# Second attention pass as two row-tiled products, with value products for two key steps at a time

## The edit

The scores of a step are no longer split by head but by a tile of 512 queries; one tile holds both heads. Each head's second pass is two accumulated products: one of 64 rows (the same rows and layout as the first pass, now shared with it) and one of 34 rows (the third parts and the two rows of maxima). The heads lie in rows 0 and 64 on. Six probability buffers replace four, of the same size in f1 (in f2 a buffer holds 1024 values where it held 512). The value products come in every even step, for the two steps before. The rows that had to be filled with zeros are gone.

```diff
-    MAIN, REST, ROWS, MAXIMA = (0, 64), (64, 32), ((0, 98), (0, 128)), (96, 0)
+    ROWS, MAXIMA = (0, 64), 2 * DH
+    NQ = query_tokens // G
+    NPB = 6
...
-        probs = [sb(f"probs{i}", [P, query_tokens]) for i in range(4)]
+        probs = [sb(f"probs{i}", [P, 2, G]) for i in range(NPB)]
...
-        score = [ps(f"score{i}", [P, query_tokens]) for i in range(2)]
+        score = [ps(f"score{i}", [P, 2, G]) for i in range(2)]
...
+        def tiles(u, k):
+            return range((u * KT + k) * NQ, (u * KT + k + 1) * NQ)
...
-            return [(qs[i][0:32, 1].bitcast(F32), 0.0), (ks[i][0:32, 1].bitcast(F32), 0.0), (ks[i][0:2, 1], 1.0), (ks[i][96:98, 0], 1.0)]
+            return [(ks[i][row + MAXIMA:row + MAXIMA + 2, 1], 1.0) for row in ROWS]
...
             for i in range(2, NB):
+                pool.wait_ge(va_ready, i)
                 set_rows(i)
...
-                for h in range(2):
-                    n = u * KT + k
-                    act.wait_ge(score_made, 2 * n + h + 1)
-                    if n >= 2:
-                        act.wait_ge(pv_done, n - 1)
-                    nc.scalar.activation(probs[(2 * k + h) % 4][:, :], score[h][:, :], ACT.Exp,
+                for n in tiles(u, k):
+                    act.wait_ge(score_made, n + 1)
+                    if n >= NPB:
+                        act.wait_ge(pv_done, (n - NPB) // NQ + 1)
+                    nc.scalar.activation(probs[n % NPB][:, :, :], score[n % 2][:, :, :], ACT.Exp,
...
-            def second_pass(u, k, h):
-                n = u * KT + k
-                rows = slice(*ROWS[h])
...
-                if n:
-                    pe.wait_ge(exp_done, 2 * (n - 1) + h + 1)
-                for q in range(0, query_tokens, G):
-                    mm = nc.tensor.matmul(score[h][:, q:q + G], ks[u % NB][rows, h, k * P:(k + 1) * P],
-                                          qs[u % NB][rows, h, q:q + G], start=True, stop=True)
+            def second_pass(u, k, n):
+                queries = slice(n % NQ * G, (n % NQ + 1) * G)
...
+                if n >= 2:
+                    pe.wait_ge(exp_done, n - 1)
+                for part, count in enumerate((4 * DH, 2 * DH + 2)):
+                    for h in range(2):
+                        rows = slice(ROWS[h], ROWS[h] + count)
+                        mm = nc.tensor.matmul(score[n % 2][:, h], ks[u % NB][rows, part, k * P:(k + 1) * P],
+                                              qs[u % NB][rows, part, queries], start=part == 0, stop=part == 1)
                 mm.then_inc(score_made, 1)
...
-                    second_pass(u, k, 0)
-                    second_pass(u, k, 1)
+                    for n in tiles(u, k):
+                        second_pass(u, k, n)
                     for x in ahead[2:]:
                         first_pass(x)
-                    if k:
-                        products(u, k - 1)
-                    elif u:
-                        products(u - 1, KT - 1)
+                    if k % 2 == 0 and (u or k):
+                        for of in ((u, k - 2), (u, k - 1)) if k else ((u - 1, KT - 2), (u - 1, KT - 1)):
+                            products(*of)
...
-            products(units - 1, KT - 1)
+            for k in (KT - 2, KT - 1):
+                products(units - 1, k)
```

More of the change, by code:

```diff
@@ L1046, in load @@
                 if u >= NB:
-                    sp.wait_ge(score_made, (u - NB + 1) * 2 * KT)
+                    sp.wait_ge(score_made, (u - NB + 1) * KT * NQ)
                 q, k, at = qs[u % NB], ks[u % NB], u % NB
@@ L1050, in load @@
                     of_q, of_k = qk_d[0, 2 * u + h, :, :, 0:query_tokens], qk_d[1, 2 * u + h]
-                    sp.dma_start(k[MAIN[h]:MAIN[h] + 64, h], of_k[0:2].rearrange("(o b) d t -> o (b d) t", o=1).broadcast_to([2, 2 * DH, T])
+                    sp.dma_start(k[ROWS[h]:ROWS[h] + 64, 0], of_k[0:2].rearrange("(o b) d t -> o (b d) t", o=1).broadcast_to([2, 2 * DH, T])
                                  ).then_inc(loaded[at], 16)
                     for part in range(2):
-                        sp.dma_start(q[MAIN[h] + 32 * part:MAIN[h] + 32 * part + 32, h],
+                        sp.dma_start(q[ROWS[h] + 32 * part:ROWS[h] + 32 * part + 32, 0],
                                      of_q[part:part + 1].broadcast_to([2, DH, query_tokens])).then_inc(loaded[at], 16)
@@ L1069, in max_rows @@
                     for h in range(2):
-                        at = MAXIMA[h] + part
-                        sp.dma_start(qs[u % NB][at:at + 1, h], neg[h * QT:(h + 1) * QT, part]).then_inc(rows_in[u % NB], 16)
+                        at = ROWS[h] + MAXIMA + part
+                        sp.dma_start(qs[u % NB][at:at + 1, 1], neg[h * QT:(h + 1) * QT, part]).then_inc(rows_in[u % NB], 16)
             def store(b):
@@ L1132, in load_rest @@
                 if u >= NB:
-                    pool.wait_ge(score_made, (u - NB + 1) * 2 * KT)
+                    pool.wait_ge(score_made, (u - NB + 1) * KT * NQ)
                 q, k, at = qs[u % NB], ks[u % NB], u % NB
@@ L1136, in load_rest @@
                     of_q, of_k = qk_d[0, 2 * u + h, :, :, 0:query_tokens], qk_d[1, 2 * u + h]
-                    pool.dma_start(q[REST[h]:REST[h] + 32, h], of_q[0:3:2]).then_inc(rest_in[at], 16)
+                    pool.dma_start(q[ROWS[h]:ROWS[h] + 32, 1], of_q[0:3:2]).then_inc(rest_in[at], 16)
                     for r, part in enumerate((2, 0)):
-                        pool.dma_start(k[REST[h] + r * DH:REST[h] + (r + 1) * DH, h], of_k[part]).then_inc(rest_in[at], 16)
+                        pool.dma_start(k[ROWS[h] + r * DH:ROWS[h] + (r + 1) * DH, 1], of_k[part]).then_inc(rest_in[at], 16)
             load_rest(0)
@@ L1284, in first_pass @@
                     if u < NB:
-                        pe.wait_ge(rows_set[u], 4)
+                        pe.wait_ge(rows_set[u], 2)
                     pe.wait_ge(loaded[u % NB], (u // NB + 1) * 6 * 16)
                 free(x)
-                rows = slice(MAIN[h], MAIN[h] + 4 * DH)
-                nc.tensor.matmul(bank(x)[:, :], qs[u % NB][rows, h, p * P:(p + 1) * P], ks[u % NB][rows, h, half * G:(half + 1) * G],
+                rows = slice(ROWS[h], ROWS[h] + 4 * DH)
+                nc.tensor.matmul(bank(x)[:, :], qs[u % NB][rows, 0, p * P:(p + 1) * P], ks[u % NB][rows, 0, half * G:(half + 1) * G],
                                  start=True, stop=True).then_inc(ring_made, 1)
@@ L1297, in turn_maxima @@
                 nc.tensor.transpose(bank(x)[0:2 * QT, 0:P], mx[:, :], ident[:, :]).then_inc(ring_made, 1)
-            def second_pass(u, k, h):
-                n = u * KT + k
-                rows = slice(*ROWS[h])
-                if k == 0 and h == 0:
+            def second_pass(u, k, n):
+                queries = slice(n % NQ * G, (n % NQ + 1) * G)
+                if k == 0 and n % NQ == 0:
                     pe.wait_ge(rest_in[u % NB], (u // NB + 1) * 6 * 16)
                     pe.wait_ge(rows_in[u % NB], (u // NB + 1) * 64)
-                if n:
-                    pe.wait_ge(exp_done, 2 * (n - 1) + h + 1)
-                for q in range(0, query_tokens, G):
-                    mm = nc.tensor.matmul(score[h][:, q:q + G], ks[u % NB][rows, h, k * P:(k + 1) * P],
-                                          qs[u % NB][rows, h, q:q + G], start=True, stop=True)
+                if n >= 2:
[5 more added lines that the diff above has]
+                                              qs[u % NB][rows, part, queries], start=part == 0, stop=part == 1)
                 mm.then_inc(score_made, 1)
             def products(u, k):
-                pe.wait_ge(exp_done, (u * KT + k) * 2 + 2)
+                pe.wait_ge(exp_done, (u * KT + k + 1) * NQ)
                 if k == 0:
@@ L1322, in products @@
                     h, q = s // 2, s % 2
-                    mm = nc.tensor.matmul(acc[32 * s:32 * s + 32, :], va[u % NB][:, k, h, :],
-                                          probs[(2 * k + h) % 4][:, q * HQ:(q + 1) * HQ],
+                    n, at = tiles(u, k)[q * HQ // G], q * HQ % G
+                    mm = nc.tensor.matmul(acc[32 * s:32 * s + 32, :], va[u % NB][:, k, h, :], probs[n % NPB][:, h, at:at + HQ],
                                           start=k == 0, stop=k == KT - 1)
```

## What the kernel has to compute

```python
q = (src @ Wq).reshape(Bb, Tt, H, DH).transpose(0, 2, 1, 3)      # H = 16 heads, DH = 16
k = (src @ Wk_c @ Wk).reshape(Bb, Tt, H, DH).transpose(0, 2, 1, 3)
v = (src @ Wv_c @ Wv).reshape(Bb, Tt, H, DH).transpose(0, 2, 1, 3)
q = _apply_rope(q, sin, cos)
k = _apply_rope(k, sin, cos)
attn = jnp.einsum('bhqd,bhkd->bhqk', q, k) / np.sqrt(DH).astype(np.float32)
attn = jax.nn.softmax(attn, axis=-1)
sa = jnp.einsum('bhqk,bhkd->bhqd', attn, v)
```

## Where the time went without the edit

| | |
|---|---|
| timed runs, median | 2333.47 us |
| profiled execution: own time and span, slowest core (core 0) | 2372.3 us (the records run over the whole execution; there is no separate time) |
| its spans, cores 0 to 3 | 2357.3 to 2372.3 us, mean granted clock 0.875 to 0.885 |
| its spans, cores 4 to 7 | 2315.8 to 2325.1 us, mean granted clock 0.915 to 0.916 |
| PE busy on core 0 | 2044.9 us (86%) |
| DVE busy on core 0 | 1560.5 us (66%) |
| ACT busy on core 0 | 1017.2 us (43%) |

### Profiler output for the unedited kernel

One profiled execution on the slowest core, in us unless ns is written; L12 is line 12 of the kernel. 1 busy time (PEld: TensorE's weight loads), 2 busy tenths in 40 slices (PEclk: granted clock), 3 DMA queues, 4 the chain that ended last, 5 costly groups with the idle time before them and its releaser, 6 DMA issues. The chain is left out here.

```text
span 2372.3 us, 31646 instructions; the slowest of 8 cores (2315.8 to 2372.3 us)
## 1 busy us (share of the span) xinstructions
PE 2044.9 (86%) x11010; PEld 1227.8 (52%) x11010; DVE 1560.5 (66%) x3292; ACT 1017.2 (43%) x1550; POOL 805.9 (34%) x892
## 2 busy tenths in 40 slices
PE   6999948999999999999564999999938999537968
PEld 5898821222222222222553898989837777412246
DVE  5887637888899999995473454444427776435633
ACT  3444514666676777777341222222222221115720
POOL 3457864223221111100153233333326542056310
PEclk8888856888899999999786999999959999758979
DMA  4014542112211211200633001010040000243110
GB/s 120 10 60 119 171 136 79 52 47 54 75 54 33 59 51 36 59 15 1 177 137 120 21 21 41 21 41 21 14 129 24 27 19 10 65 125 101 51 47 9
DMA packets 116722, 145.47 MB, mean 61 GB/s; under 512 B 22516, under 2 KB 91380, under 8 KB 115926
## 3 DMA queue, kind: packets, MB, share of 16 engines
q1 hardware_dynamic: 92982, 106.66, 14.9%
q0 software_dynamic: 23584, 36.80, 5.4%
HBM read 94.02 MB, written 49.03 MB: 60 GB/s over the span
## 5 line engine op out<-in xcount | busy, mean ns | idle before, releaser
L1211 DVE TENSOR_REDUCE f_fa_pm<-f_fa_ring 128x1 f32<-128x512 f32 x1152 | 732.9, 684 | 100.5 <-PE f_fa_ring L1290 90.9
L1181 ACT ACTIVATE f_fa_probs<-f_fa_score 128x1024 f32<-128x1024 f32 (+1 forms) x640 | 565.9, 936 | 352.4 <-PE f_fa_score L1310 351.8
L1310 PE MATMUL f_fa_score<-f_fa_qs,f_fa_ks 98*128 98x512 bf16 (+1 forms) x1152 | 326.1, 402 | 27.7 <-DMA f_fa_qs<-f_fa_neg 14.6
L1323 PE MATMUL f_fa_acc<-f_fa_probs,f_fa_va 128*32 128x512 f32 (+1 forms) x2560 | 331.7, 592 | 1.0 <-ACT f_fa_probs L1181 1.0
L1290 PE MATMUL f_fa_ring<-f_fa_ks,f_fa_qs 64*128 64x512 bf16 x1152 | 278.1, 416 | 56.9 <-DMA f_fa_qs<-ffn_qk 55.2
L1290 PEld LDWEIGHTS f_fa_ring<-f_fa_ks,f_fa_qs 64*128 64x128 bf16 x1152 | 65.7, 93 | 407.8 <-DVE f_fa_pm L1211 287.8
L1124 POOL COPY f_fa_va<-f_fa_values 128x256 f32<-128x256 f32 x40 | 15.8, 395 | 534.2 <-PE f_fa_acc L1323 509.3
L1310 PEld LDWEIGHTS f_fa_score<-f_fa_qs,f_fa_ks 98*128 98x128 bf16 (+1 forms) x1152 | 92.1, 100 | 185.2 <-issue 108.0
L1863 POOL TENSOR_TENSOR fe_hl<-fe_v,fe_hh 128x384 fp32r<-128x384 f32 x88 | 88.8, 1015 | 103.2 <-ACT fe_hh L1902 103.0
L1944 DVE SCALAR_TENSOR_TENSOR fe_acc<-fe_ex,fe_row,fe_acc 128x256 f32<-128x256 f32 x132 | 63.9, 484 | 86.7 <-PE fe_ex L2019 83.3
L2709 POOL TENSOR_TENSOR ra_prod<-ra_q 128x1024 f32<-128x1024 f32 x32 | 73.0, 2280 | 98.0 <-ACT ra_q L2750 97.5
(11 more groups left out here) (448 smaller groups left out, 4499.1 us busy)
## 6 DMA issues: line engine op xcount, KB each, us to landing
ffn_qk<-fr_parts SPq DMA_DIRECT2D x96, 128.0 KB, 2.4
f_fa_ks<-ffn_qk SPq DMA_DIRECT2D x80, 128.0 KB
f_fa_raw<-w POOLq DMA_DIRECT2D x20, 512.0 KB, 5.4
fe_row<-sorted_rows SPq DMA_DIRECT2D x11, 780.0 KB, 4.5
f_fa_qs<-ffn_qk SPq DMA_DIRECT2D x128, 64.0 KB
f_fa_ks<-ffn_qk POOLq DMA_DIRECT2D x160, 32.0 KB, 3.0
f_fa_values<-ffn_values SPq DMA_DIRECT2D x5, 1024.0 KB, 12.4
fr_x<-x SPq DMA_DIRECT2D x8, 512.0 KB, 9.3
```

Of the source, the lines that this page charges most:

```text
L1181: nc.scalar.activation(probs[(2 * k + h) % 4][:, :], score[h][:, :], ACT.Exp, scale=SCALE).then_inc(exp_done, 1)
L1211: nc.vector.tensor_reduce(pm[:, j % 2, j // 4, j // 2 % 2:j // 2 % 2 + 1], bank(x)[:, :], AX.X, ALU.max).then_inc(ring_read, 1)
L1310: mm = nc.tensor.matmul(score[h][:, q:q + G], ks[u % NB][rows, h, k * P:(k + 1) * P], qs[u % NB][rows, h, q:q + G], start=True, stop=True)
L1323: mm = nc.tensor.matmul(acc[32 * s:32 * s + 32, :], va[u % NB][:, k, h, :], probs[(2 * k + h) % 4][:, q * HQ:(q + 1) * HQ], start=k == 0, ...
```

## Measured

Slower: a run takes 3.3% more time than it did.

The changed kernel takes 1.0334 times as long as the kernel before (95% interval 1.0315 to 1.0352), about 78 us more. Its median over five runs is 2415.01 us; two of the five, and some runs of the kernel before, fell into a slower state of the chip, so the ratio compares fast runs alone, 2412.30 to 2415.01 us against 2333.45 to 2339.52. I had forecast 2368 us, 35 us more, so the direction was right and the size was less than half of what came.

A forecast was written before the change was run, and what follows sets the result against it. The prediction took VectorE, starved behind double value blocks by a three-bank ring, to bound the first stage. From 2333 us, +42 (first stage), -10 (second stage) and +3 (result's turn) gave 2368 us, range 2325 to 2400.

The forecast's parts named there:

- 42 for the first stage: First attention stage: two steps take 5.65 us against 5.22, +1.7 us per unit, less some 0.4; 32 units give +42 us.
- 3 for turning the result: The result's turn behind a double block of value products was to add about 3 us.
- 10 less for the second stage: Small second stage: value blocks half as long, covered by the ring; 64 steps win some 0.15 us each, -10 us.
- TensorE sets the pace before, VectorE is close behind: First stage before the change: TensorE sets the 2.61 us step; VectorE takes 0.65 us per reduction, 0.60 when fed freely.
- The heads' products of 64 and 34 rows overlap, and changes of row layout fall away: First stage, second pass: streamed columns stay the same; TensorE's own work for two steps is 4.6 us instead of 5.22.
- A double block outlasts the ring's three banks, VectorE starves for 0.7 to 0.9 us in two steps and can't catch up: First stage: 2.54 us to the next result against at most 1.8 us of queued reductions; two steps take 5.65 us.
- Some 0.4 us of a unit's other waits disappear into the idle time: First stage: VectorE's starving absorbs some 0.4 us of each unit's other waits, reducing the loss of 1.7 us per unit.

## Looking back

### Why the direction was right and the size less than half

The main cause of the 78 us is the issue of the value products for two steps at a time. Put back alone, to one step at a time, the kernel took 2322.27 us, 0.9892 times the kernel before; put alone into the kernel before, it made it 1.0404 times as long. A unit of the first attention stage takes 22.42 us before, 24.59 changed, 21.63 with the new second pass and single blocks, 25.31 with the old second pass and double blocks. Four double steps, each with one block of value products for two steps of keys, make a unit.

The forecast was 35 us more: 42 for the first stage, 3 for turning the result, 10 less for the second stage. Point by point:

- *TensorE sets the pace before, VectorE is close behind.* The traces agree. Before, in the first stage, TensorE is busy 98.9 of 100 us, and VectorE makes a reduction in 0.65 us where it needs 0.60 when fed freely. No run relieved one of the two in the kernel before.
- *The heads' products of 64 and 34 rows overlap, and changes of row layout fall away.* Held. From the second pass to the next first-pass pair it is 0.87 us instead of 0.97, from the pair to the second pass 0.23 instead of 0.32. The Trainium skill ("TensorEngine Tiling (Array Packing)", Key Properties) says that changing the tiling mode, and not just the tile, drains TensorE; the 0.1 us at each border that vanished agrees with it. By itself the new second pass is worth 0.7 to 0.8 us a unit.
- *A double block outlasts the ring's three banks, VectorE starves for 0.7 to 0.9 us in two steps and can't catch up.* Held: 0.86 us idle before a run of eight reductions (0.71 to 1.13 in the four double steps of a unit), and two steps of 5.74 us against 5.65 forecast. The Trainium skill ("Perfetto Trace Analysis", Optimization Strategy) says that a gap that repeats on the engine that should be saturated can mean too little space for the next tile, the number of buffers included. The gap here does lie at a ring of three banks, but the shorter block removes it with the same three: VectorE then waits 2.4 us in 200 instead of 29.3.
- *Some 0.4 us of a unit's other waits disappear into the idle time.* This step failed. Beyond its double steps a unit took 22.42 - 4 x 5.22 = 1.54 us before and 24.59 - 4 x 5.74 = 1.63 us after: it grew by 0.09 instead of shrinking by 0.4. VectorE's own division, maxima and negatives take 0.26 + 0.62 + 0.19 + 0.27 + 0.28 = 1.62 us a unit; that is work of the engine that now sets the pace. It isn't absorbed by the idle time: the four waits of a unit add up to 3.56 us, no less than 4 x 0.86. Over 32 units the term is 0.49 x 32 = 16 us too small. The forecast had 3 us more for the result's turn behind a double block, which is time of the same kind, so 13 us are missing here; with the result turned in another step a unit still took 24.52 us, 0.07 less, which is 2 us over 32 units. The 0.09 us by which each double step was forecast short make another 11 (0.09 x 4 x 32).
- *The second stage's value blocks are half as long, the ring covers them, and the stage wins 10 us.* Failed. The ring does not cover them: VectorE runs dry behind a block there too (0.54 us in one case), and TensorE then waits for a bank between single first-pass products. TensorE's own work of two steps would be 0.23 + 0.44 + 0.23 + 0.54 + 1.00 = 2.44 us; the shortest double step of a unit takes 2.93 (core 4, 2239.71 to 2242.64), where two steps took 2.86 before. A unit without a long wait takes 13.6 us against 12.8. From the first to the last unit the stage has a median of 94.1 us on cores 4 to 7, against 91.2 before. The 1.72 us a step from which I started was an average over waits at the heads of units; a step by itself took 1.43. With single blocks a unit takes 12.7 to 12.9 us, no less than before, so the new second pass alone didn't win the 10 us either; why is left open.
- The start of the first stage, from the first reduction to the first finished unit, is 3.7 us longer (63.2 against 59.5); I had no term for it. It comes with the double blocks too: 63.8 us with them alone, 60.1 with the new second pass alone.

Together: 42 + 3 + 13 + 11 + 4 = 73 us for the first stage, where the traces of one core show 72 (68.2 + 3.7), and some 3 for the second. The remaining 3 of the 78 us can't be placed: the other stages differ by some microseconds in either direction from core to core and run to run.

One thing more was not foreseen: a second loop just behind VectorE's, read from a trace and not tested by itself: ScalarE has two score tiles, and during a double block it gets no new one. With VectorE's reductions made shorter (half of the columns) the double steps fell from 5.74 to 5.46 us only, not to the 4.7 us of TensorE's work, and a unit took 22.58 us, still 2.23 more than with single blocks and the same short reductions (20.35). So VectorE's starving sets the pace in the changed kernel, but curing it alone would have given back little: a fourth ring bank at most 0.28 us of the 0.52 that a double step lost. That is an inference from the half reductions; no run had the fourth bank.

### What to carry to other kernels

When one engine feeds another through a short ring of buffers, compare the longest stretch in which it issues nothing for the ring, plus the time to the first new result, with (banks x time of one consumption), and do so for every consumer and every position in the loop. Batching that saves the producer 0.07 us a step cost 0.37 us here, because it made that stretch 2.5 us where the ring held 1.8. Do the sum for the smaller call too: blocks half as long starved VectorE there as well. And once the sum makes another engine the limit, take its whole work of a unit, the small operations too, as fully exposed.

### What the runs showed of the hardware

- Four f32 value products of 512 columns in four groups of 32 columns (8 records) take 1.00 us up to the next product of another layout; two such sets in one block take 1.86. By this difference a border between layouts costs about 0.14 us there; between the first and the second pass it is 0.1 us (0.32 against 0.23).
- A second pass with twice the products and weight loads (8 of 64 and 34 rows instead of 4 of 98 and 128) took less time, 0.87 against 0.97 us: with the two heads in different halves of the rows, its eight loads of about 0.1 us each opened no gap between the products.
- A reduction of 128x512 f32 out of PSUM has records of 0.68 us, but follows its predecessor at 0.60 to 0.62 us, as the records overlap. In the kernel before VectorE showed 97% busy in f1 at 0.65 us a reduction, and so still had some 8% to give on them.
